# Axial attention with both norms on one core: eps of the layer norm moved to GpSimd, filling products and a new order in the last two pairs, an own buffer for the last output rows

**Profile.** How to read it: one execution, slowest core, us unless ns; L and a number is a source line. 1 busy time by engine, 2 the same in 40 slices (tenths; PEclk the granted TensorE clock), 3 DMA queues, 4 the chain that set the end, 5 groups by cost and what they waited for, 6 DMA issues and landing times.

```text
span 300.9 us, 10723 instructions
## 1 busy us (share of the span) xinstructions
PE 271.1 (90%) x4200; PEld 224.6 (75%) x4200; DVE 247.2 (82%) x544; ACT 193.1 (64%) x288; POOL 197.4 (66%) x178
## 2 busy tenths in 40 slices
PE   2597697699999999999999999999999999999774
PEld 2476475478887878887878787878787888888653
DVE  1398784858899989999999999999999977777684
ACT  0101346675969697878787878787878887866220
POOL 8103384899896969696969696969696856350000
PEclk9997999999999999999999999999999999999799
DMA  5980000007476668575757576766666666676001
GB/s 154 302 198 0 1 2 2 2 13 182 108 169 152 158 161 186 128 173 140 172 142 169 144 166 147 165 149 161 153 159 155 158 160 161 159 168 150 17 20 54
DMA packets 34601, 38.84 MB, mean 129 GB/s; under 512 B 4880, under 2 KB 21904, under 8 KB 34576
## 3 DMA queue, kind: packets, MB, share of 16 engines
q1 hardware_dynamic: 33168, 37.77, 52.8%
q10 hardware_dynamic: 1408, 0.72, 0.8%
HBM read 4.92 MB, written 4.19 MB: 30 GB/s over the span
## 4 chain that ended last, share of the span: by engine, by line
PE 45%; DVE 17%; issue 10%; POOL 8%; SPq 7%; DMA 6%; ACT 5%; ACTq 0%; DVEq 0%; POOLq 0%
PE work_b L921 8%; PE work_a L921 7%; SPq L276 7%; PE score_ps L987 6%; PE sum_ps L1017 6%; PE attn_ps L1032 5%; DVE row_max L707 5%; PE sum_ps L1044 4%; DMA x_sb<-in_x 4%; POOL qk_part L385 3%; ACT probs L488 2%; PE score_ps L1003 2%; DVE ch_stats L651 2%; PE work_a L908 2%; DMA stack<-qk_part 2%
## 5 line engine op out<-in xcount | busy, mean ns | idle before, releaser
L385 POOL TENSOR_TENSOR qk_part<-qk,qk_part 128x512 f16<-128x512 f32 x56 | 64.1, 1166 | 35.6 <-ACT qk_part L463 35.6
L707 DVE TRANSPOSE_TENSOR_REDUCE row_max<-score_ps 128x32 fp32r<-128x1024 f32 x64 | 75.8, 1221 | 7.6 <-PE score_ps L977 4.8
L488 ACT ACTIVATE probs<-score_ps,exp_scale 128x1024 f32<-128x1024 f32 x64 | 67.8, 1112 | 17.7 <-PE score_ps L1003 17.0
L1017 PE MATMUL sum_ps<-probs,sum_cols 128*32 128x128 f32 x992 | 34.4, 280 | 0.0
L1032 PE MATMUL attn_ps<-probs,v_sb 128*32 128x128 f32 x992 | 33.6, 277 | 0.0
L1044 PE MATMUL sum_ps<-wo_sb,og 128*128 128x128 f32 x240 | 32.8, 279 | 0.0
L463 ACT CAST qk_part<-qk 128x512 f16<-128x512 f32 x56 | 32.2, 632 | 0.0
L987 PE MATMUL score_ps<-stack 128*128 128x128 f16 x448 | 30.1, 220 | 1.1 <-DMA stack<-qk_part 1.0
L987 PEld LDWEIGHTS score_ps<-stack 128*128 128x128 f16 x448 | 25.1, 98 | 7.1 <-issue 5.0
L1044 PEld LDWEIGHTS sum_ps<-wo_sb,og 128*128 128x128 f32 x240 | 29.2, 192 | 0.3 <-issue 0.2
L459 ACT COPY qk<-work_b 128x512 f32<-128x512 f32 x28 | 16.4, 587 | 19.1 <-PE work_b L921 19.1
(11 more groups left out here) (157 smaller groups left out, 628.4 us busy)
## 6 DMA issues: line engine op xcount, KB each, us to landing
stack<-qk_part SPq DMA_DIRECT2D x224, 128.0 KB, 2.4
out<-y_sb SPq DMA_DIRECT2D x32, 128.0 KB, 1.9
x_sb<-in_x SPq DMA_DIRECT2D x7, 512.0 KB, 8.2
x_sb<-in_x SPq DMA_DIRECT2D x2, 256.0 KB, 5.8
w_sb<-in_L_conv_Wkv ACTq DMA_DIRECT2D x1, 256.0 KB, 7.6
w_sb<-in_L_conv_Wq ACTq DMA_DIRECT2D x1, 128.0 KB, 6.5
w_sb<-in_L_conv_Wg ACTq DMA_DIRECT2D x1, 128.0 KB, 7.1
wo_sb<-in_L_conv_Wo ACTq DMA_DIRECT2D x1, 128.0 KB, 6.8
```

Of the source, the lines that this page charges most:

```text
L385: nc.gpsimd.tensor_tensor(qk_part[:, b, 2 * j + 1, g], qk[:, g, j], qk_part[:, b, 2 * j, g], ALU.subtract).then_inc(qk_lo, 1)
L488: nc.scalar.activation(probs[:, pb, HALVES[half]], score_ps[:, HALVES[half]], ACT.Exp, scale=exp_scale[:, 1:2]).then_inc(probs_sb, 1)
L707: nc.vector.tensor_reduce(row_max[:, quads, 0:SUM_BLOCKS], score_ps[:, quads].rearrange("p r k (c t) -> p r (k c) t", c=SUB), AX.X, ALU.ma ...
L1017: done = nc.tensor.matmul(to[q, :], sum_cols[:, k], probs[:, pb, r, k], start=k == 0, stop=k == HEAD_ROWS - 1)
```

**Timings so far.**

| what | before |
|---|---|
| time, median of 3 | 302.65 us |
| profiled execution: its own time, its span | 302.68 us, 300.9 us |
| PE busy | 271.1 us (90%) |
| DVE busy | 247.2 us (82%) |
| POOL busy | 197.4 us (66%) |
| from 100 to 250 us: PE, DVE, POOL busy | 148.62, 138.41, 122.89 us of 150 |
| granted clock from 100 to 250 us | 1.00 |
| granted clock from 276.7 to 284.9 us | 0.79 |
| granted clock from 284.9 to 293 us | 1.00 |
| sums, then weighted values (L1017, L1032) in the stretch that starts at 281.37 us | 1.93, 1.88 us |
| the same in the stretch that starts at 289.49 us | 1.08, 1.08 us |
| idle time of POOL ahead of L385, 56 times | 35.6 us, released by ACT L463 |

**Reference program.**

```python
# x: (1, 64, 128, 128) float32; 8 heads of 32; inner = 256
def _axial_attn(x, ln_g, ln_b, Wq, Wkv, Wg, bg, Wo, bo):
    mu = mean(x, -1); var = mean(square(x - mu), -1)
    xn = (x - mu) * rsqrt(var + LN_EPS) * ln_g + ln_b
    q = xf @ Wq
    k, v = split(xf @ Wkv)
    dots = einsum('bhid,bhjd->bhij', q * SCALE, k)
    attn = softmax(dots)
    out = einsum('bhij,bhjd->bhid', attn, v)
    gates = sigmoid(xf @ Wg + bg)
    return out * gates @ Wo + bo

x = x + _axial_attn(_gn(x), ...)      # _gn: group norm, 32 groups, over all rows
```

**Change tried.** Eps is no longer added by VectorE in `ln_variance`; GpSimd adds it from a constant tile ahead of the power. In the last step VectorE gates the attention of the pair before ahead of the maxima, not behind them, and TensorE runs four 128x128 by 128x256 products ahead of `transpose_max` and two behind it, into a bank that is free. The last pair's output rows go to a part of `xg`, which is not used any more, and not to the second output buffer.

```diff
+END_WARM_UPS = 4
+        eps_cols = sb("eps_cols", [P, ROWS])
+        last_y = xg[:, 0, 0:PAIR]
...
-            for pair in (2 * STEPS - 3, 2 * STEPS - 2, 2 * STEPS - 1):
+            for pair in (2 * STEPS - 3, 2 * STEPS - 2):
                 store(pair, pair % 2)
+            store(2 * STEPS - 1, 1, last_y)
...
+            nc.gpsimd.memset(eps_cols[:], EPS)
...
             def ln_scale(it, b):
                 pool.wait_ge(ln_mv_ready, it + 1)
-                nc.gpsimd.tensor_tensor(ln_rstd[:, b], ln_mv[:, b, :, 1], minus_half[:], ALU.pow).then_inc(ln_pool, 1)
+                nc.gpsimd.tensor_tensor(ln_rstd[:, b], ln_mv[:, b, :, 1], eps_cols[:], ALU.add).then_inc(ln_eps, 1)
+                pool.wait_ge(ln_eps, it + 1)
+                nc.gpsimd.tensor_tensor(ln_rstd[:, b], ln_rstd[:, b], minus_half[:], ALU.pow).then_inc(ln_pool, 1)
...
-                done.then_inc(ln_bn, 1)
-
-            def ln_variance(it, b):
-                dve.wait_ge(ln_bn, 2 * it + 2)
-                nc.vector.tensor_scalar(ln_mv[:, b, :, 1], ln_mv[:, b, :, 1], EPS, None, ALU.add).then_inc(
-                    ln_mv_ready, 1)
+                done.then_inc(ln_mv_ready, 1)
...
-                if not is_int(pair) or pair >= 2:
+                if to is None and (not is_int(pair) or pair >= 2):
                     dve.wait_ge(y_stored[pb], 16 * it)
...
                 invert(2 * it - 2)
+                if not has_next(it):
+                    gate_attention(it - 1, 1 - b, 0)
                 for n in range(2):
                     find_max(2 * it, n)
-                gate_attention(it - 1, 1 - b, 0)
+                if has_next(it):
+                    gate_attention(it - 1, 1 - b, 0)
...
-            add_residual(last, 1, 1, score_ps[:, 0].rearrange("p k t -> p (k t)"))
+            add_residual(last, 1, 1, score_ps[:, 0].rearrange("p k t -> p (k t)"), last_y)
...
+                if not nxt:
+                    pe.wait_ge(gate_sb, 2 * STEPS)
+                    warm_up(END_WARM_UPS, work_a[:, 0:PT])
                 transpose_max(2 * it)
+                if not nxt:
+                    warm_up(2, work_a[:, 0:PT])
...
+                if not nxt:
+                    warm_up(END_WARM_UPS, work_a[:, 0:PT])
                 transpose_max(2 * it + 1)
+                if not nxt:
+                    warm_up(2, work_a[:, 0:PT])
```

More of the change, by code:

```diff
@@ L161, in axial_attention @@
         ln_mv_ready = sem("ln_mv_ready")
+        ln_eps = sem("ln_eps")
         ln_pool = sem("ln_pool")
@@ L290, in copy_stacks, with store @@
                     copy_stack(sp, b, slot, r, stacked[b])
-            def store(pair, buf):
+            def store(pair, buf, source=None):
+                source = y_sb[:, buf] if source is None else source
                 sp.wait_ge(y_rdy, pair + 1)
-                sp.dma_start(out_rows[:, bass.ds(PAIR * pair, PAIR), :], y_sb[:, buf]).then_inc(y_stored[buf], 16)
+                sp.dma_start(out_rows[:, bass.ds(PAIR * pair, PAIR), :], source).then_inc(y_stored[buf], 16)
             def step(it, b):
@@ L746, in divide_by_sums, with add_residual @@
                 nc.vector.tensor_tensor(to, gated[:], inv_sb[:], ALU.mult).then_inc(og_sb, 1)
-            def add_residual(it, half, pb, bank=out_bank):
+            def add_residual(it, half, pb, bank=out_bank, to=None):
                 pair = 2 * it + half
@@ L751, in add_residual @@
                 dve.wait_ge(res_ready, it + 1)
-                if not is_int(pair) or pair >= 2:
+                if to is None and (not is_int(pair) or pair >= 2):
                     dve.wait_ge(y_stored[pb], 16 * it)
                 rows = bass.ds(PAIR * pair, PAIR)
-                nc.vector.tensor_tensor(y_sb[:, pb], bank[:, 0:PT].rearrange("p (s c) -> p s c", s=PAIR),
+                to = y_sb[:, pb] if to is None else to
+                nc.vector.tensor_tensor(to, bank[:, 0:PT].rearrange("p (s c) -> p s c", s=PAIR),
                                         x_sb[:, rows, :], ALU.add).then_inc(y_rdy, 1)
@@ L775, in _ @@
             ln_combine(0, 0)
-            ln_variance(0, 0)
             powers_of_two()
@@ L790, in _ @@
             ln_stats_of(1, 1)
-            dve.wait_ge(ln_bn, 3)
+            dve.wait_ge(ln_bn, 2)
             ln_combine(1, 1)
-            ln_variance(1, 1)
             scale_of_exp()
@@ L808, in _ @@
             ln_stats_of(2, 0)
-            dve.wait_ge(ln_bn, 5)
+            dve.wait_ge(ln_bn, 3)
             ln_combine(2, 0)
-            ln_variance(2, 0)
             first_lower_parts(1)
@@ L819, in first_step @@
                 ln_stats_of(3, 1)
-                dve.wait_ge(ln_bn, 7)
+                dve.wait_ge(ln_bn, 4)
                 ln_combine(3, 1)
-                ln_variance(3, 1)
                 ln_stats_of(4, 0)
@@ L836, in step @@
                 if has_third(it):
-                    dve.wait_ge(ln_bn, 2 * it + 7)
+                    dve.wait_ge(ln_bn, it + 4)
                 if has_second(it):
@@ L841, in step @@
                     ln_combine(it + 3, 1 - b)
-                    ln_variance(it + 3, 1 - b)
                 invert(2 * it - 1)
+                if not has_next(it):
+                    gate_attention(it - 1, 1 - b, 1)
                 for n in range(2):
                     find_max(2 * it + 1, n)
-                gate_attention(it - 1, 1 - b, 1)
+                if has_next(it):
+                    gate_attention(it - 1, 1 - b, 1)
                 combine_max(2 * it + 1)
```

**Forecast.** TensorE bounds the middle (148.62 of 150 us busy) but once a step waits for VectorE. Terms: -2.6 + 0.2 - 0.2 - 1.0 = -3.6 us, so 299.0 us, between 297.0 and 301.0.

**After the run.** Run time went down by 0.9%.

The kernel after takes 299.47 us (median of 20, from 298.46 to 300.88); the kernel before takes 302.37 us in the same comparison (median of 20, from 299.88 to 305.35). The ratio is 0.991, with a 95% interval from 0.9891 to 0.9929: 2.9 us faster. The two profiled executions differ by more, 302.68 to 298.52 us, since executions of the kernel before scatter over 5 us.

The account below looks back on a forecast made before the run.

Parts of the forecast that it names:

- The middle: Middle steps: without eps on VectorE the maxima end earlier and TensorE's 0.23 us wait closes; twelve steps, counted as 2.6 us.
- GpSimd's new addition: Eps added on GpSimd: a small operation that its idle time, 35.6 us in all, takes.
- The first norms: First norms, which are on the path: GpSimd's small operation costs perhaps 0.2 us there.
- The last step: End of the last step: clock kept against cost of the filling, nearly level, minus 0.2 us.
- the kept clock: Last step, sums and weighted values: if the filling keeps the clock, 1.6 us return.
- The cost: Last step: the filling makes the turn come 0.7 us later in each of two pairs, 1.4 us.
- The filling: Last step, ahead of the turn: four products of 256 columns take about 1.9 us; the gap is 1.08 us.
- the gate ahead of the maxima: Last step, VectorE: moving the gate ahead of the maxima gives nothing.
- The own buffer: Last residual, which waited 1.59 us for a store: an own output buffer gives 1.0 us.
- The whole end: Last step and own buffer together: minus 0.2 us and minus 1.0 us.

**Why the prediction came out right, and where its terms were off.**

The forecast was 299.0 us, from 297.0 to 301.0, with 0.90 for faster; measured were 299.47 us against 302.37.

**The main cause.** Taking eps off VectorE is the largest single part of the win. With that alone the kernel took 300.52 us against 302.41, 1.9 us by the medians (ratio 0.9965, interval 0.993 to 1.0), where the full change won 2.9 us. The two profiled executions give the same 1.9 us, beside 0.8 us for the last step and 1.0 us for the own buffer. In nine steps of the middle VectorE was late with the maxima of the second half, and TensorE, which had almost no other idle time there, had to wait for them. The addition of 128x4 took 0.85 us because it stood still while GpSimd's operation ran: with GpSimd idle it took 0.17 us, and a maximum over the same four columns, put in its place, took 0.16 us in all 16 cases and gave 1.5 us (300.93 us), with GpSimd just as busy (197.2 us, before 197.4). The Trainium skill has the rule behind it ("SBUF — State Buffer", section "SBUF: two separate sides"): one pair of SBUF ports is shared by VectorE's two-port operations and GpSimd, and whoever holds it keeps it for the whole instruction. The trace agrees: all twelve additions of the middle ended 0.03 or 0.04 us after a GpSimd operation, one of them at 178.77 us after 178.74. That the addition takes that pair and the maximum doesn't is an inference from their times; no run shows the ports.

**The middle, foretold 2.6 us from twelve steps.** The kind of gain was right and so was its place, and GpSimd's new addition (0.20 us) was hidden, as foretold. The term was too large by its number of steps. The 0.23 us read from one step holds in seven of the eight steps between pairs 8 and 24 (1.62 us together, after 0.05 us lost again at each next first turn), but TensorE stood for the maxima in nine steps of the kernel before and not in twelve. Nine times 0.23 us is 2.1 us, and the gain of one of the nine was lost again at the next turn, which leaves 1.9 us. The trace's lead ahead of the last step is 2.39 us, but 0.51 us of it come from a single wait for a copy, which the profiled execution of the kernel before has and that of the kernel after lacks. Without it the lead is 1.9 us too, and so is the gain of eps alone by the medians. So the term was about 0.7 us too large; the lead of 2.39 us looks like the 2.6 foretold only through that wait.

**The first norms, foretold 0.2 us slower.** The traces show nothing like that: GpSimd's first power starts at 31.03 us, before at 30.99, and the turns of the first three pairs start within 0.05 us of each other.

**The last step, foretold as a win of 0.2 us.** This term missed as well. The gain was right: the kept clock shortened the stretch from the shift to the next scores from 3.91 to 2.22 us, 1.7 us, and with the filling taken out of the full change the granted clock fell again, to 0.59, and the sums took 1.93 us. All four profiled kernels without the filling show such a fall in the last step (0.51 to 0.59, sums in 1.77 to 1.94 us), and none of the three with it (sums in 1.08 us). The cost was put at 1.4 us and was 0.9 us in the traces: 0.44 us in pair 30 (1.69 less the 1.25 won) and 0.42 us in pair 31. The net is 0.83 us. Two mis-sized parts lie in it. The filling was taken as 1.9 us of delay; the profile does record 1.89 us, but in pair 30 the next product starts 1.54 us after the first of the filling, as the recorded end overlaps it (in pair 31 it is 1.67 us: there the maxima ended only 0.05 us ahead of the turn). And that the gate ahead of the maxima "gives nothing" was too kind: without the filling the turn of pair 30 started 3.50 us behind the scores and not 3.10, so the gate costs 0.4 us there, and 0.15 us in pair 31. The products hide nearly all of it: with the gate put back the turn still started 3.39 us behind the scores in both pairs, where the full change has 3.39 and 3.52, since TensorE was busy until then. The sum behind the 1.4 us was also off by its own figures: twice the 1.11 us measured for half the work is 2.2 us and not 1.9, and 1.9 less the gap of 1.08 us is 0.8 us a pair and not 0.7. With the second slip mended the cost is 1.6 us, with both 2.3 us, and no win is left; that the forecast had the right sign here is luck.

**The own buffer, foretold 1.0 us.** Measured 1.01 us: the last residual starts 1.19 us behind its product and not 2.20. With eps moved alone and the old buffer kept, the wait for the store was still there (1.68 us).

The whole end (last step and buffer) was foretold at 1.2 us. With it alone the kernel took 301.23 us, 1.2 us less by the medians, but its profiled execution shows 1.8 us. That the medians meet the forecast there is luck in part, since the term of the last step missed in the trace. The difference, and the 4.1 us between the spans of before and after beside 2.9 us of the medians, lies within the scatter between executions (299.88 to 305.35 us for the kernel before). Part of that scatter goes with the clock: of the 30 executions of the kernel before that ran beside the experiments, the seven with a mean granted clock of 0.994 took 301.0 us on average, the eight with 0.989 (as in the profiled execution) 302.2 us, and the eight with 0.983 303.2 us. A stretch of 3.5 us at 0.51 takes about 0.006 off the mean of 300.9 us (an estimate from these figures). So the clock may fall in the last step in only some of the executions; without their traces that isn't shown.

**What to carry to other kernels.**

Look at tiny operations whose time varies: an addition on four columns that takes 0.17 us in one place and 0.85 in another is waiting, and the end of a neighbour's operation says for whom. Move it or change its form if its engine is late for the bottleneck. Before a wait seen in one step is multiplied by the number of steps, count the steps that have it: here nine and not twelve. Filling products paid here because the gap was followed by work on the chain that ran at half clock without them; they also push back what stands behind them, so size them by the gap. An operation moved into a gap ahead of the one that the next engine waits for takes more than the gap if it is longer than it: here 0.67 us of work delayed the turn by up to 0.4 us.

**What the runs showed of the hardware.**

Two operations of VectorE with the same four columns, at the same place, took 846 ns (tensor_scalar, median) and 158 ns (tensor_reduce) beside a running operation of GpSimd. bn_aggr ran beside GpSimd unharmed as well (four in 0.37 us at 177.52, in 0.38 us at 30.33 with GpSimd idle).

One larger operation of VectorE waits in the same way and still does in the kernel after: the cut of the transposed rows (`xt_cut`, a tensor_scalar over 128x512) took 0.42 us where GpSimd was idle. Where it started beside a running operation of GpSimd it took up to 1.05 us, and in both kernels it ended 0.28 or 0.29 us behind the end of that operation. What moving it would give was not measured.

In the last step, gaps of TensorE of 1.08 and 0.79 us in a row were, in the kernel before, followed by 3.5 us at a granted clock of 0.51, which is 1.2 GHz for nearly all of it; the same two gaps in the next pair, in the same trace, were followed by none (sums in 1.08 us). The first pair had also waited 0.41 us ahead of its scores; without the filling the fall came with no such wait (gaps of 1.49 and 0.72 us). So the gaps before a fall don't by themselves tell that it will come.
